# A masked second attention without mask matmuls, and another order in a quantised last stage

**Profiler page.** One profiled execution on the slowest core, in us unless ns is written; L12 is line 12 of the kernel. 1 busy time (PEld: TensorE's weight loads), 2 busy tenths in 40 slices (PEclk: granted clock), 3 DMA queues, 4 the chain that ended last, 5 costly groups with the idle time before them and its releaser, 6 DMA issues. The chain is left out here.

```text
span 1000.6 us, 19860 instructions
## 1 busy us (share of the span) xinstructions
PE 922.0 (92%) x6150; PEld 836.1 (84%) x6150; DVE 786.5 (79%) x1577; ACT 544.8 (54%) x1861; POOL 361.3 (36%) x307
## 2 busy tenths in 40 slices
PE   7899999999999877768799999999966999999997
PEld 5789999999999866646599999999955888888886
DVE  3787787786777559999677777776778999999985
ACT  3688788887788522233355555555543444444432
POOL 4344343442233337584210001000044445545442
PEclk9999999999999979888799999999979999999999
DMA  9300100100000040001000000000000000000000
GB/s 292 114 2 1 26 2 1 27 1 1 2 1 2 1 160 0 0 2 11 1 0 0 0 0 0 0 0 0 1 1 0 12 21 16 16 21 16 22 17 32
DMA packets 30051, 20.57 MB, mean 21 GB/s; under 512 B 15036, under 2 KB 28716, under 8 KB 29996
## 3 DMA queue, kind: packets, MB, share of 16 engines
q1 hardware_dynamic: 29996, 19.89, 6.7%
HBM read 15.37 MB, written 4.19 MB: 20 GB/s over the span
## 5 line engine op out<-in xcount | busy, mean ns | idle before, releaser
L592 ACT ACTIVATE sx<-sx,mn 128x77 f32<-128x77 f32 x512 | 176.5, 353 | 14.6 <-DVE mn L709 14.6
L403 POOL TENSOR_TENSOR sx<-sx,rs 128x1232 f32<-128x1232 f32 x32 | 72.1, 2253 | 114.7 <-DVE rs L716 114.7
L592 ACT ACTIVATION_READ_ACCUMULATOR sx<-sx,mn 128x1 f32 x512 | 99.4, 194 | 0.0
L1412 POOL TENSOR_TENSOR X<-X,crow 128x256 f32 (+1 forms) x32 | 23.4, 733 | 204.9 <-DVE xn L193 204.9
L1376 POOL TENSOR_TENSOR q_out<-q_grid,q_scale 128x960 f32<-128x960 f32 (+2 forms) x37 | 59.4, 1606 | 82.9 <-DVE q_grid L1366 73.2
L120 PE MATMUL d_ps_g<-wgu_high,xqT_high 128*128 128x512 f32 (+1 forms) x192 | 77.0, 401 | 11.8 <-DVE xqT_low L1724 11.8
L519 PE MATMUL a_ps_y<-VO_high,pT_high 128*128 128x256 f32 x320 | 82.8, 298 | 0.4 <-ACT pT_high L582 0.4
L1348 POOL TENSOR_TENSOR q_v<-q_in,q_inv 128x960 f32<-128x960 f32 (+2 forms) x37 | 61.5, 1663 | 54.4 <-DVE q_inv L1341 54.4
L519 PE MATMUL a_ps_y<-VO_low,pT_high 128*128 128x256 f32 x320 | 78.6, 284 | 0.0
L1483 PE MATMUL c_ps_o<-VB,c_pT 128*128 (+4 forms) x640 | 74.2, 272 | 0.0
L1483 PEld LDWEIGHTS c_ps_o<-VB,c_pT 128*128 128x128 f32 (+1 forms) x640 | 74.0, 192 | 0.0
(11 more groups left out here) (224 smaller groups left out, 2847.5 us busy)
## 6 DMA issues: line engine op xcount, KB each, us to landing
X<-in_x SPq DMA_DIRECT2D x4, 1024.0 KB, 9.4
out<-X SPq DMA_DIRECT2D x32, 128.0 KB, 1.7
wnat<-in_ffn_gu SPq DMA_DIRECT2D x1, 1408.0 KB, 8.1
mask<-in_mask_a SPq DMA_DIRECT2D x4, 308.0 KB, 6.0
mask<-in_mask_c SPq DMA_DIRECT2D x4, 308.0 KB, 6.6
X<-in_L_WkT SPq DMA_DIRECT2D x2, 512.0 KB, 5.2
X<-in_L_WvT SPq DMA_DIRECT2D x2, 512.0 KB, 9.9
Wq<-in_L_Wq SPq DMA_DIRECT2D x1, 1024.0 KB, 9.0
```

The source lines that it names most:

```text
L403: nc.gpsimd.tensor_tensor(by_head(sx[:, t % 2, :]), by_head(sx[:, t % 2, :]), rs[:].unsqueeze(2).to_broadcast([P, H, NK]), ALU.mult).then_ ...
L592: op = nc.scalar.activation(s, s, ACT.Exp, bias=mn[:, k:k + 1], scale=-1.0, accum_out=sm[:, k:k + 1])
L1412: nc.gpsimd.tensor_tensor(X[:, t, :], X[:, t, :], crow[:], ALU.add).then_inc(bias_in, 1)
```

**Starting point.**

| what | value |
|---|---|
| time, 3 runs | 1004.41 us median, 1000.39 to 1004.53 |
| profiled execution | 1002.45 us, span 1000.6 us |
| TensorE busy | 922.0 us (92%) |
| TensorE weight loads | 836.1 us (84%) |
| VectorE busy | 786.5 us (79%) |
| ScalarE busy | 544.8 us (54%) |
| GpSimd busy | 361.3 us (36%) |
| first attention, L403 GpSimd TENSOR_TENSOR, 128x1232 | x32, mean 2253 ns |

**Reference program.**

```
x = x + xattn0(layernorm(x), ctx, masks)       # 16 heads of 64
x = x + ffn0(layernorm(x))                     # base, shared and routed low rank parts
x = x + xattn1(layernorm(x), ctx, ctx, mask)   # the second attention
x = x + ffn1(layernorm(x))                     # the last stage

xattn1: q = split(Q @ Wq.T + bq); k, v likewise      # 16 heads of 16, 77 keys
        scores = einsum(q, k) / 4
        scores = scores + where(mask == 0, -1e9, scores)
        out = einsum(softmax(scores), v) joined @ Wo.T + bo
ffn1:   fp4(x): per block of 16 values, scale = max(|x|) / 6, value rounded to a grid of 8 steps, times scale
        h = silu(fp4(x) @ fp4(w_gate).T) * (fp4(x) @ fp4(w_up).T)     # 256 -> 704
        out = fp4(h) @ fp4(w_down).T                                  # 704 -> 256
```

**Change tried.** In the second attention the three matmuls that add the mask are gone. VectorE copies the scores out of PSUM with the sign turned and the mask applied (`masked_scores`), and takes one minimum over all 16 heads in SBUF (`minima`); GpSimd subtracts it in place (`subtract`); ScalarE takes the exponential in place, with a negative factor. The buffer has two halves. The queries' scale moves into the weights, and the high and low parts of the queries come straight from PSUM. The statistics fold and root for the second half of the tiles come one step later.

In the last stage VectorE's order within a step becomes: rounding, block maxima, low part of the hidden values, reciprocals, product of the same tile (before: of the tile before), low part of x of the next tile. TensorE's down product comes one step later. The 64-column chunk becomes the first, and ScalarE writes its quantised columns twice (`repeated`), so that one transpose gives 128 rows. The weights for rows 64 to 127 are the low part of the same weights, moved by one DMA in the setup. That chunk then takes two matmuls in place of three.

The core of the diff (leading blanks cut; "..." where lines are left out). The product now writes `qin[1 - u]`, and `ps_h`, `wd` and the setup's weight moves follow the new order of the chunks through `hidden_rows`.

```diff
+def hidden_rows(c):
+
+    return slice(0, HALF) if c == 0 else slice(HALF + (c - 1) * P, HALF + c * P)
...
+sp.wait_ge(low_done, NGU + 1)
+sp.dma_start(wd[0][HALF:P, 0, :].bitcast(FP32), wd[1][0:HALF, 0, :].bitcast(FP32)).then_inc(ld_vb, 16)
+sp.wait_ge(ld_vb, 16 * (len(places) + 1))
...
-nc.vector.tensor_scalar(factor[:], any_c[:], 1.0, None, ALU.add)
+nc.vector.tensor_scalar(factor[:], any_c[:], 1.0, -1.0, ALU.add, ALU.mult)
 dve.wait_ge(ld_c, LD_C)
 nc.vector.tensor_scalar(bq[:], bq[:], DH1 ** -0.5, None, ALU.mult)
+nc.vector.tensor_scalar(WT["q"][:], WT["q"][:], DH1 ** -0.5, None, ALU.mult)
...
-def scales(dve, i, u):
+def block_maxima(dve, i, u):
     n = count(i)
     if valid(i - 1):
         dve.wait_ge(h_done, i)
     if valid(i + AHEAD):
         dve.wait_ge(xn_ready, i + AHEAD + 1)
-    m, s, r = (span(i, b[:]) for b in (amax, scale[u], inv[u]))
+    m = span(i, amax[:])
     nc.vector.tensor_reduce(m, blocks(span(i, qin[u][:])), AX.X, ALU.max, apply_absolute_value=True
                             ).then_inc(amax_done, 1)
+
+def reciprocals(dve, i, u):
+    n = count(i)
+    m, s, r = (span(i, b[:]) for b in (amax, scale[u], inv[u]))
...
-    nc.gpsimd.tensor_tensor(blocks(span(i, qout[u][:])), blocks(span(i, grid[:])), spread(span(i, scale[u][:])),
+    nc.gpsimd.tensor_tensor(blocks(span(i, qout[u][:, HALF:])), blocks(span(i, grid[:])), spread(span(i, scale[u][:])),
                             ALU.mult).then_inc(q_done, 1)
+
+def repeated(act, i, u):
+
+    act.wait_ge(q_done, count(i))
+    nc.scalar.activation(qout[u][:, 0:HALF], qout[u][:, HALF:P], ACT.Copy).then_inc(twice_done, 1)
...
+def subtract(t, u):
+    pool.wait_ge(min_done, t + 1)
+    nc.gpsimd.tensor_tensor(by_head(sx[:, u, :]), by_head(sx[:, u, :]),
+                            mn[:].unsqueeze(2).to_broadcast([P, H, NK]), ALU.subtract).then_inc(sub_done, 1)
+
+def step(t, u):
+    if valid(t + 2):
+        bias(t + 2)
+    if valid(t):
+        subtract(t, u)
+
+for t in range(-2, 2):
+    step(t, t % 2)
 root(pool, folds["c"], 1, REST_C)
-with pool.Fori(2, T) as t:
-    bias(t)
+with pool.Fori(1, T // 2 - 1) as k:
+    for u in range(2):
+        step(2 * k + u, u)
+for t in range(T - 2, T):
...
-mm = nc.tensor.matmul(by_head(bank_cols(ps_s, h0, h1)), identb[:],
-                      bias_c[:, t, :].unsqueeze(1).to_broadcast([P, h1 - h0, NK]),
-                      start=False, stop=True, skip_group_check=True)
-if g >= 1:
-    mm.then_inc(scores_done, 1)
...
-    act.wait_ge(q_low, t)
+    act.wait_ge(scores_done, NG * t)
 for m in range(DC):
-    nc.scalar.activation(q[:, m, :], ps_x[:, m * P:(m + 1) * P], ACT.Identity,
-                         bias=bq[:, m:m + 1], scale=DH1 ** -0.5).then_inc(q_out, 1)
-act.wait_ge(q_out, 2 * t + 2)
-if later(t):
-    act.wait_ge(scores_done, 2 * t)
-nc.scalar.activation(qT[0][:], q[:], ACT.Copy).then_inc(q_high, 1)
+    op = nc.scalar.activation(qT[0][:, m, :], ps_x[:, m * P:(m + 1) * P], ACT.Identity, bias=bq[:, m:m + 1])
+op.then_inc(q_high, 1)
...
-def exps(t):
+def exps(t, u):
     act.wait_ge(sub_done, t + 1)
-    if later(t):
-        act.wait_ge(pT_done, 3 * t)
-    nc.scalar.activation(ex[:], sc[:], ACT.Exp, scale=factor[:, bass.ds(t, 1)]).then_inc(exp_done, 1)
+    nc.scalar.activation(sx[:, u], sx[:, u], ACT.Exp, scale=factor[:, bass.ds(t, 1)]).then_inc(exp_done, 1)
...
-nc.vector.tensor_tensor(qT[1][:], q[:], qT[0][:], ALU.subtract).then_inc(q_low, 1)
+    dve.wait_ge(scores_done, NG * t)
+for m in range(DC):
+    op = nc.vector.scalar_tensor_tensor(out=qT[1][:, m, :], in0=ps_x[:, m * P:(m + 1) * P],
+                                        scalar=bq[:, m:m + 1], in1=qT[0][:, m, :],
+                                        op0=ALU.add, op1=ALU.subtract)
...
-def maxima(t):
-    dve.wait_ge(scores_done, 2 * t + 1)
-    nc.vector.tensor_reduce(mx[:, 0:12], ps_s[:, 0:2 * BANK].rearrange("p (g w) -> p g w", g=2)[:, :, 0:6 * NK]
-                            .rearrange("p g (h k) -> p g h k", k=NK), AX.X, ALU.max)
-    dve.wait_ge(scores_done, 2 * t + 2)
-    nc.vector.tensor_reduce(mx[:, 12:16], by_head(bank_cols(ps_s, 12, 16)), AX.X, ALU.max
-                            ).then_inc(max_done, 1)
-
-def subtract(t):
-    dve.wait_ge(max_done, t + 1)
+def masked_scores(t, u):
+
+    for g, (h0, h1) in enumerate(HEADS):
+        dve.wait_ge(scores_done, NG * t + g + 1)
+        if g == 0 and (not isinstance(t, int) or t >= 2):
+            dve.wait_ge(pT_done, 3 * (t - 1))
+        nc.vector.scalar_tensor_tensor(out=by_head(sx[:, u, h0 * NK:h1 * NK]), in0=by_head(bank_cols(ps_s, h0, h1)),
+                                       scalar=-1.0, in1=bias_c[:, t, :].unsqueeze(1).to_broadcast([P, h1 - h0, NK]),
+                                       op0=ALU.mult, op1=ALU.subtract).then_inc(masked, 1)
+
+def minima(t, u):
+
+    dve.wait_ge(masked, NG * (t + 1))
     if later(t):
-        dve.wait_ge(exp_done, t)
-    for n, (h0, h1) in enumerate(HEADS):
-        op = nc.vector.tensor_tensor(by_head(sc[:, h0 * NK:h1 * NK]), by_head(bank_cols(ps_s, h0, h1)),
-                                     mx[:, h0:h1].unsqueeze(2).to_broadcast([P, h1 - h0, NK]), ALU.subtract)
-    op.then_inc(sub_done, 1)
+        dve.wait_ge(sub_done, t)
+    nc.vector.tensor_reduce(mn[:], by_head(sx[:, u, :]), AX.X, ALU.min).then_inc(min_done, 1)
...
-    maxima(t)
+    masked_scores(t, u)
 if valid(t - 2):
     low_out(t - 2)
+if valid(t + 2):
+    front(t + 2)
 if valid(t):
-    subtract(t)
+    minima(t, u)
 if valid(t + 1):
     low_q(t + 1)
 if is_tile(t, T):
-    scales(dve, -4, 0)
-    scales(dve, -3, 1)
+    block_maxima(dve, -4, 0)
+    reciprocals(dve, -4, 0)
+    block_maxima(dve, -3, 1)
+    reciprocals(dve, -3, 1)
 if valid(t - 1):
     norm(t - 1)
-if valid(t + 2):
-    front(t + 2)
 if is_tile(t, T - 1):
     shifts(dve, MOST, 1)
 if is_tile(t, T):
     rounded(dve, -4, 0)
 if is_tile(t, T + 1):
-    scales(dve, -2, 0)
+    block_maxima(dve, -2, 0)
+    reciprocals(dve, -2, 0)
 if valid(t - 2):
     residual(t - 2)
-if is_tile(t, -1) or is_tile(t, 0):
-    for k in range(REST.start + (t + 1) * G, REST.start + (t + 2) * G):
+if is_tile(t, 0) or is_tile(t, 1):
+    for k in range(REST.start + t * G, REST.start + (t + 1) * G):
         op = nc.vector.bn_stats(stats[:, k, :], X[:, k, :])
     op.then_inc(stats_b, 1)
-if is_tile(t, 0):
+if is_tile(t, 1):
     dve.wait_ge(stats_b, T // G)
...
-dve.wait_ge(hT_out, 2 * t + 2)
+dve.wait_ge(hT_out, t + 1)
 if not isinstance(t, int) or t >= 2:
     dve.wait_ge(y_done, t - 1)
-nc.vector.tensor_tensor(low[:, 0:FULL, :], ps_h[:, 0:FULL * P].rearrange("p (c n) -> p c n", n=P),
-                        high[:, 0:FULL, :], ALU.subtract)
-r = FROWS[-1]
-nc.vector.tensor_tensor(low[0:r, FULL, :], ps_h[0:r, FULL * P:FC * P], high[0:r, FULL, :],
+nc.vector.tensor_tensor(low[:], ps_h[:, 0:FC * P].rearrange("p (c n) -> p c n", n=P), high[:],
                         ALU.subtract).then_inc(hT_low, 1)
...
 if has(i - 2):
     rounded(dve, i - 2, u)
-if valid(i - 1):
-    product(i - 1, u)
-if valid(i):
-    low_x(i)
 if has(i):
-    scales(dve, i, u)
+    block_maxima(dve, i, u)
 if valid(i - 4):
     low_h(i - 4, u)
+if has(i):
+    reciprocals(dve, i, u)
+if valid(i):
+    product(i, u)
+if valid(i + 1):
+    low_x(i + 1)
 if valid(i - 5):
     residual(i - 5)
...
-                        pe.wait_ge(q_done, count(t + 1))
+                        pe.wait_ge(twice_done, t + 1)
                         if later(t):
                             pe.wait_ge(hT_low, t)
                         for c in range(FC):
-                            mm = nc.tensor.transpose(ps_h[0:FROWS[c], c * P:(c + 1) * P], qout[u][:, c * P:c * P + FROWS[c]], ident[:])
+                            mm = nc.tensor.transpose(ps_h[:, c * P:(c + 1) * P], qout[u][:, c * P:(c + 1) * P], ident[:])
                         mm.then_inc(hT_done, 1)
                     def down(t, u):
                         pe.wait_ge(hT_low, t + 1)
                         if later(t):
                             pe.wait_ge(x_done, t)
-                        for c in range(FC):
-                            mm = split_product(nc, ps_y[:, 0:D], [h[0:FROWS[c], c, :] for h in hqT[u]],
-                                               [w[0:FROWS[c], c, :] for w in wd], c == 0, c == FC - 1)
+                        for n, h in enumerate(hqT[u]):
+                            nc.tensor.matmul(ps_y[:, 0:D], h[:, 0, :], wd[0][:, 0, :], start=(n == 0), stop=False)
+                        for c in range(1, FC):
+                            mm = split_product(nc, ps_y[:, 0:D], [h[:, c, :] for h in hqT[u]], [w[:, c, :] for w in wd],
+                                               False, c == FC - 1)
                         mm.then_inc(y_done, 1)
                     def step(i, u):
                             gate_up(i)
                         if valid(i + 1):
                             transposes(i + 1, 1 - u)
```

(102 more changed lines are left out.)

4 lines of the change are left out of this document (1 added, 3 removed).

**Outcome.** Run time went down by 1.5%.

The changed kernel takes 988.03 us (median of 4, 986.39 to 988.28), the kernel before 1003.29 us in the same comparison. The ratio is 0.9851, 95% interval 0.9836 to 0.9866: 15.3 us or 1.5% faster. The forecast was 981 us, range 966 to 994.

The account below looks back on a forecast made before the run. The prediction took TensorE, with no idle time, to bound both touched stages, VectorE binding as well in the last. From 1004.4 us it took off 19 for the second attention and 4.5 for the last stage: 981 us, range 966 to 994.

Parts of the forecast that it names:

- The size of that step: Second attention: removing three mask matmuls saves TensorE 0.64 us a tile, about 20 us over 32 tiles, taken as 19 us.
- The new chain: Second attention: scores to exponential ends about 8.6 us after a step's start; TensorE wants it at about 9.4; fits narrowly.
- The minimum: Second attention, VectorE: one minimum put at 1.4 us; with three masked copies it replaces two maxima and a subtraction, no change.
- The strongest way to the other side: Second attention: late GpSimd chain and slowed VectorE make a tile 8.0 us, not 7.8, kernel 1011 us; slower had chance 0.06.
- 19 us for the attention: Second attention: the gain taken for the whole kernel from the removed mask matmuls, with the new chain fitting narrowly.
- I forecast 4.5 us: Last stage: VectorE loses work, TensorE then limits, one of eighteen down matmuls fewer; 0.15 us a tile, 4 to 5 us.
- Contention: Last stage: GpSimd's division runs beside the product, not the first rounding (1646 ns, twin 1158); part of the difference may return.
- the largest term: Second attention: the gain from removing the three mask matmuls a tile, 19 us.

**Why the prediction was right on the whole, and where it missed.**

**The main cause.** The kernel is 15.3 us faster (988.0 against 1003.3 us) mainly because three mask matmuls a tile no longer stand in TensorE's stream in the second attention. There TensorE shows no idle time before or after (201.6 of the loop's 201.6 us, and 179.5 of 179.5). With nothing but those matmuls removed from the old kernel, its mask left out, a tile went from 7.75 to 7.18 us and the kernel from 1002.5 to 984.3 us. With the whole change a tile also takes 7.18 us. The last stage's part of the change added about 4.6 us, and a longer end of the attention took 6.3 us away.

**The size of that step was close.** I scaled the overlapping matmul durations by 0.61 and got 0.64 us a tile; it was 0.57. Over 32 tiles I made that 20 us and took 19. Removed alone, they gave 18.1 us, 16.2 of them by the attention's last residual in the profiled executions.

**The new chain fits the loop, as forecast.** I put the chain from the scores through mask, minimum, GpSimd's subtraction and exponential at 8.6 us after the step's start, and TensorE's need at 9.4. In the trace after, one step's scores start at 692.60, the exponential ends at 701.39, and the transposes that read it start at 702.02 us: 8.8 and 9.4. The minimum, put at 1.4 us, took 1.43. The strongest way to the other side, a chain that comes late and a tile of 8.0 us, did not come in the loop.

**The step that failed: 19 us for the attention.** The attention's part of the change alone brought 10.4 us. I had counted a price per tile and looked for lateness only within the loop; the end of the attention I put at nothing, without a reason. In the drain, the time from the last residual addition of the loop to the last one of the attention, no new tile covers the chain. There GpSimd, which in the old kernel had no subtraction to do, has the last tile's subtraction (2.25 us) and then the root (4.17 us), the power that the next stage's layernorm needs. VectorE waited 4.4 us for that root with the output work of two tiles behind it, ScalarE waited 2.75 us for what VectorE makes of it, and TensorE then 2.2 us for ScalarE. TensorE's clock stood at 0.50 for nearly 24 us; in the old kernel it fell as well, but only behind the drain. The drain took 29.6 us instead of 23.3. With the root moved ahead of the subtraction nothing was gained that can be told from noise (986.3 us, drain 28.4 us). With the last subtraction on VectorE, so that GpSimd has only the root, the drain took 23.9 us again and the kernel 984.7 us. VectorE's subtraction is also shorter, 1.44 us, and how much of the 5.7 us is due to that is not shown.

The Trainium skill, page "TensorE: Matmul & The Clock Gate", Part 1, says that "the default state is throttled, and activity releases the throttle". The trace agrees: the clock was 1.00 while TensorE was busy without a gap, and 0.54 and 0.50 in the two 12 us stretches that begin 12 and 24 us into the drain, in which it was busy for 9.3 and 7.6 us, with 49 and 27 matmuls.

**The last stage: the size was right by luck, the reason wrong.** I forecast 4.5 us; the last stage's part of the change brought 4.6, give or take 2, the difference between the attention's part alone and the whole. But I had said that VectorE would get free and TensorE then limit at 0.15 us less a tile. In the loop the gain was 0.04 us a tile (7.36 to 7.32 us). VectorE's durations in one tile sum to 7.39 us, before 7.65, so 0.26 us of work went. But in the new order VectorE comes to the write of the scales 1.9 us after the end of the rounding (it was 2.2 us), and GpSimd, which reads the old scales until then, starts 0.23 us after that end and needs 1.83 us, 2.06 us in all. VectorE stood about 0.22 us a tile, and TensorE, waiting for VectorE's low part of x, showed 5.9 us idle in 139. With two more scale buffers and without the wait the tile took 7.02 us and the kernel 979.6 us. So VectorE's chain with this wait in it set the pace there, not TensorE. Most of the stage's real gain, 4.2 us, came after its loop. No run took that end apart; one matmul less in eighteen over its 11 tiles at 0.11 us, the distance of two such matmuls' starts in the trace, would be 1.2 us of it, an estimate.

**Contention, right in direction.** I expected part of the 0.5 us difference between the two rounding operations of one shape back. I had said that GpSimd's division would run beside the product instead; it starts there, but still reaches into the rounding. In two steps before, it ran 0.65 and 0.62 us into the first rounding, which took 1.66 and 1.64 us; in two steps after, 0.54 and 0.44 us, and it took 1.55 and 1.46. The second, which GpSimd leaves alone, took 1.16 us in both. In all four the rounding got longer by the overlap less about 0.15 us. The mean went from 1646 to 1510 ns. The Trainium skill, page "GPSIMD Engine Reference", Specifications, says that GpSimd shares its SBUF interfaces with VectorE and contends with its instructions that have two SBUF inputs; both operands of this one lie in SBUF, and the trace agrees.

The forecast of the whole, 981 us, was 7 us low. It landed within the range because the size of the largest term was close, the drain that I had left out, 6.3 us, was smaller than the 13 us between the forecast and the range's upper end, and the last stage's 4.5 us came out for another reason.

**What to carry to other kernels.**

Price a moved operation three times: in the loop, in the fill and in the drain. An engine that is idle in the loop may be the one whose next job, here a 4.2 us root, the drain waits for. When an order within a step is changed, look at each buffer's reader on the slower engine: two buffers that were enough may be 0.2 us a tile short, and a freed engine then only waits. And matmuls that only add a mask cost their full share of a stream without gaps, here 0.57 us a tile for three.

**What the runs showed of the hardware.**

The root, a power taken by GpSimd on 128 partitions, took 4.17 us for 24 columns, 2.9 us for 16 and 1.64 for 8: about 0.16 us for each further column, where its subtraction needed 2.25 us for 1232 columns, 0.002 us a column. Two GpSimd operations that touch so unlike amounts of data can't be ranked by size.

Time won in a drain need not stay won: with the last subtraction on VectorE 5.7 us came back in the drain, but 2.8 us were lost again by the first residual of the last stage (48.1 us instead of 45.3). The clock in the 12 us behind that drain was 0.61. With the mask matmuls alone removed it was 0.61 there too, after a drain of the same 23.9 us, and the same stretch took 44.7 us, with the last stage in its old form. So the clock alone does not explain the loss, and its cause stays open.
